# Broadcasting the first pair's running maxima with matmuls, a second home for the second pair's memory results, and new orders on all engines

## The diff under test

For the first pair the DRAM store, the broadcast load and the GpSimd select are gone. TensorE multiplies g_rows by eight selecting matrices (max_sel, built by GpSimd in the tile kt) into the attention tiles (bc), and VectorE adds a mask while it writes the mb tile (sel0). The second pair's memory results go to the tile prob_t, used as um_of[1], instead of um; the wait of ScalarE's u steps and the first pair's pt steps change with it. Dummy matmuls can now be placed anywhere (spare): the lists hold 35 dummies where they held 32. The lists of all six engines and queues are in another order throughout.

```diff
 PLAN tensor, its beginning
-        0.warm.17 0.xt.0.0 0.xt.0.1 0.warm.4 0.xt.1.0 0.xt.1.1 0.gate 1.xt.0.0 0.gsum 1.xt.0.1 1.xt.1.0 1.xt.1.1 1.gate 0.cols 1.gsum 0.sx.0.0
-        0.sx.0.1 0.sx.0.2 0.sx.0.3 0.sx.1.0 0.sx.1.1 0.sx.1.2 0.sx.1.3 0.u.0.0 0.u.0.1 0.u.0.2 0.u.0.3 0.u.1.0 2.xt.0.0 0.u.1.1 0.u.1.2 0.u.1.3
-        2.xt.0.1 2.xt.1.0 1.sx.0.0 1.cols 2.xt.1.1 2.gate 2.gsum 1.sx.0.1 1.u.0.0 1.sx.0.2 1.sx.0.3 1.sx.1.0 1.u.0.1 1.sx.1.1 1.sx.1.2 1.u.0.2 1.u.0.3
+        0.warm.17 0.xt.0.0 0.xt.0.1 0.xt.1.0 0.xt.1.1 0.spare.2 1.xt.0.0 0.gate 1.xt.0.1 1.xt.1.0 0.gsum 1.xt.1.1 1.gate 0.sx.0.0 1.gsum 0.bc.0 0.cols
+        0.bc.1 0.sx.0.1 0.sx.0.2 0.sx.0.3 0.u.0.0 0.sx.1.0 0.u.0.1 0.sx.1.1 0.u.0.2 0.u.0.3 0.sx.1.2 0.u.1.0 0.sx.1.3 0.u.1.1 0.u.1.2 0.u.1.3 1.sx.0.0
+        2.xt.0.0 1.cols 2.xt.0.1 2.spare.14 2.xt.1.0 2.xt.1.1 2.gate 1.u.0.0 1.sx.0.1 2.gsum 1.sx.0.2 1.sx.0.3 1.sx.1.0 1.sx.1.1 1.sx.1.2 1.spare.2
...
 PLAN sync, its beginning
-        0.ldx.0 0.gatec 0.ldx.1 1.ldx.0 0.ldkx.0 0.ldkx.1 1.ldx.1 1.ldkx.0 1.ldkx.1 0.ldvx.0 0.ldvx.1 2.ldx.0 2.ldx.1 0.ms 0.mb.0 0.mb.1 0.vecs 0.ldxr
-        1.ms 1.mb.0 2.ldkx.0 0.ldw.0 2.ldkx.1 1.ldvx.0 1.ldvx.1 1.mb.1 3.ldx.0 0.ldw.1 3.ldx.1 0.ldw.2 3.ldkx.0 2.ldvx.0 2.ms 1.ldxr 3.ldkx.1 2.mb.0
+        0.ldx.0 0.ldx.1 1.ldx.0 1.ldx.1 0.gatec 0.vecs 0.ldkx.0 0.ldkx.1 1.ldkx.0 2.ldx.0 1.ldkx.1 0.ldw.0 2.ldx.1 0.ldxr 0.ldvx.0 1.ldxr 0.ldvx.1
+        1.ms 2.ldkx.0 1.mb.0 1.ldvx.0 2.ldkx.1 0.ldw.1 1.mb.1 1.ldvx.1 3.ldx.0 0.ldw.2 3.ldx.1 3.ldkx.0 2.ldvx.0 3.ldkx.1 2.ldvx.1 2.ms 2.mb.0 2.mb.1
...
+        um_of = [prob_t[:].rearrange("p b k s u q -> p (b k s u q)")[:, 0:G * NH * (DH + 1)].rearrange("p (g h n) -> p g h n", g=G, h=NH)
+                 if p == 1 else um[:] for p in range(PAIRS)]
...
+        max_sel = kt[:].rearrange("p c b i -> p (c b i)")[:, 0:BH * P].rearrange("p (r n) -> p r n", r=BH)
+        max_mask = kt[:].rearrange("p c b i -> p (c b i)")[:, BH * P:BH * P + S]
...
 Banks.free, scores in the attention tiles
-                    wait(self.eng, c_ready, 8 * (p - 1) + NH + h + 1 if p else 0)
+                    if p == 0:
+                        self.eng.wait_ge(sel0_ready, h + 1)
+                    else:
+                        self.eng.wait_ge(c_ready, 8 * (p - 1) + NH + h + 1)
...
 GpSimd
+            def maxsel(p):
+                own.link(pool.memset(kt[:].rearrange("p c b i -> p (c b i)")[:, 0:BH * P + S], 0.0))
+                pool.affine_select(out=max_sel, in_=max_sel, compare_op=ALU.not_equal, fill=1.0, base=2 * F_ROW, pattern=[[1, BH], [0, P]],
+                                   channel_multiplier=-1)
+                pool.affine_select(out=max_mask[:, 0:P], in_=max_mask[:, 0:P], compare_op=ALU.is_ge, fill=MASKED, base=0, pattern=[[1, P]],
+                                   channel_multiplier=-1).then_inc(max_sel_ready, 1)
...
 VectorE
+            def sel0(p, b, k):
+
+                dve.wait_ge(bc_filled, b + 1)
+                rows = attn[b][:, k].rearrange("p (h q) -> p h q", h=2)
+                tile = mb[b][:, 2 * k:2 * k + 2]
+                dve.tensor_tensor(tile[:, :, 0:S], rows, max_mask.unsqueeze(1).broadcast_to([P, 2, S]), ALU.add)
+                dve.tensor_tensor(tile[:, :, S:3 * P], rows[:, :, P:S], max_mask[:, 0:P].unsqueeze(1).broadcast_to([P, 2, P]), ALU.add).then_inc(sel0_ready, 1)
...
-                        ins = dve.scalar_tensor_tensor(out=um[:, g, h, 0:DH], in0=um[:, g, h, 0:DH], scalar=u_mean[:, g, h:h + 1],
+                        ins = dve.scalar_tensor_tensor(out=um_of[p][:, g, h, 0:DH], in0=um_of[p][:, g, h, 0:DH], scalar=u_mean[:, g, h:h + 1],
...
 ScalarE
-                act.wait_ge(sel_ready, 2 * p + b + 1)
+                if p == 0:
+                    act.wait_ge(sel0_ready, 2 * b + h // 2 + 1)
+                else:
+                    act.wait_ge(sel_ready, 2 * p - 1 + b)
...
-                wait(act, x1_ready, 2 * p - 1 + b if p else 0)
-                copy(um[:, b * T:(b + 1) * T, h], src[:].rearrange("p (t n) -> p t n", t=T)[:, :, 0:DH + 1]).then_inc(u_ready, 1)
+                if p > 1:
+                    q = 0 if p == 2 else p - 1
+                    act.wait_ge(x1_ready, 2 * q + b + 1)
+                copy(um_of[p][:, b * T:(b + 1) * T, h], src[:].rearrange("p (t n) -> p t n", t=T)[:, :, 0:DH + 1]).then_inc(u_ready, 1)
...
             def pt(p, b, s):
                 src = bank.filled(("pt", b, s), p)
+                if p == 0:
+                    act.wait_ge(x1_ready, 4)
...
 TensorE
+            def bc(p, b):
+                pe.wait_ge(rows_ready, 1)
+                pe.wait_ge(max_sel_ready, 1)
+                for h in range(NH):
+                    ins = mm(attn[b][:, h // 2, (h % 2) * S:(h % 2 + 1) * S], max_sel[:, b * NH + h], g_rows[:], True, True)
+                ins.then_inc(bc_filled, 1)
...
+            def spare(p, n):
+
+                for _ in range(n):
+                    mm(attn[1][:, 1, 3 * P:4 * P], ident[:], ident[:], True, True)
```

More of the change, by code:

```diff
@@ new lines @@
+        0.bc.1 0.sx.0.1 0.sx.0.2 0.sx.0.3 0.u.0.0 0.sx.1.0 0.u.0.1 0.sx.1.1 0.u.0.2 0.u.0.3 0.sx.1.2 0.u.1.0 0.sx.1.3 0.u.1.1 0.u.1.2 0.u.1.3 1.sx.0.0
+        2.xt.0.0 1.cols 2.xt.0.1 2.spare.14 2.xt.1.0 2.xt.1.1 2.gate 1.u.0.0 1.sx.0.1 2.gsum 1.sx.0.2 1.sx.0.3 1.sx.1.0 1.sx.1.1 1.sx.1.2 1.spare.2
+        1.u.0.1 1.sx.1.3 1.u.0.2 1.u.0.3 1.u.1.0 1.u.1.1 0.nt.0 0.nt.1 1.u.1.2 1.u.1.3 0.v.0 0.k.0 0.q.0 0.k.1 3.xt.0.0 0.v.1 0.k.2 0.v.2 3.xt.0.1
+        0.q.1 3.xt.1.0 0.v.3 2.cols 0.k.3 0.s.0.0 3.xt.1.1 2.sx.0.0 0.s.0.1 3.gate 0.s.1.0 2.sx.0.1 2.u.0.0 1.nt.0 2.sx.0.2 1.nt.1 3.gsum 0.s.1.1
@@ new lines @@
+        1.q.0 1.k.0 1.q.1 0.pt.0.0 1.k.1 0.pt.0.1 1.k.2 0.pt.0.2 1.k.3 2.u.0.1 0.pt.0.3 2.sx.0.3 0.pt.1.0 1.s.0.0 0.pt.1.1 2.sx.1.0 0.pt.1.2 3.cols
+        0.pt.1.3 2.u.0.2 2.sx.1.1 1.s.0.1 0.pv.0 1.s.1.0 0.pv.1 1.s.1.1 2.u.0.3 0.o.0 1.pt.0.0 0.o.1 2.u.1.0 2.sx.1.2 1.v.0 2.u.1.1 2.sx.1.3 1.pt.0.1
+        2.u.1.2 1.pt.0.2 4.xt.0.0 2.u.1.3 1.v.1 1.pt.0.3 4.xt.0.1 1.v.2 1.pt.1.0 1.v.3 3.sx.0.0 1.pt.1.1 4.xt.1.0 1.pt.1.2 4.xt.1.1 1.pt.1.3 1.pv.0
+        1.pv.1 4.gate 1.o.0 3.sx.0.1 1.o.1 3.u.0.0 4.gsum 2.nt.0 3.sx.0.2 2.nt.1 3.u.0.1 3.sx.0.3 3.u.0.2 3.sx.1.0 3.u.0.3 3.sx.1.1 2.q.0 3.u.1.0
@@ new lines @@
+        3.sx.1.2 3.u.1.1 3.sx.1.3 3.u.1.2 2.k.0 3.u.1.3 2.v.0 2.q.1 4.cols 2.k.1 5.xt.0.0 2.v.1 5.xt.0.1 2.v.2 2.k.2 5.xt.1.0 4.sx.0.0 2.s.0.0
+        5.xt.1.1 2.k.3 2.v.3 2.s.0.1 5.gate 2.s.1.0 4.sx.0.1 3.nt.0 4.u.0.0 3.nt.1 5.gsum 2.s.1.1 3.q.0 2.pt.0.0 3.k.0 3.q.1 3.k.1 2.pt.0.1 3.k.2
+        3.s.0.0 2.pt.0.2 3.k.3 2.pt.0.3 4.sx.0.2 2.pt.1.0 3.s.0.1 4.sx.0.3 2.pt.1.1 4.u.0.1 2.pt.1.2 4.sx.1.0 2.pt.1.3 3.s.1.0 2.pv.0 3.s.1.1 2.pv.1
+        4.sx.1.1 4.u.0.2 5.cols 2.o.0 4.u.0.3 2.o.1 4.u.1.0 3.v.0 4.u.1.1 4.sx.1.2 3.pt.0.0 4.sx.1.3 4.u.1.2 3.v.1 4.u.1.3 3.v.2 3.pt.0.1 3.v.3
@@ new lines @@
+        3.pt.0.2 5.sx.0.0 3.pt.0.3 6.xt.0.0 3.pt.1.0 6.xt.0.1 3.pt.1.1 6.xt.1.0 3.pt.1.2 6.xt.1.1 3.pt.1.3 3.pv.0 6.gate 3.pv.1 6.gsum 5.sx.0.1 3.o.0
+        5.u.0.0 3.o.1 5.sx.0.2 5.u.0.1 5.sx.0.3 4.nt.0 5.u.0.2 5.sx.1.0 5.u.0.3 5.sx.1.1 6.cols 4.nt.1 5.u.1.0 5.sx.1.2 5.u.1.1 5.sx.1.3 5.u.1.2 4.k.0
+        5.u.1.3 4.q.0 4.k.1 4.v.0 7.xt.0.0 4.k.2 4.v.1 4.k.3 4.s.0.0 4.q.1 4.v.2 7.xt.0.1 4.s.0.1 4.pt.0.0 4.s.1.0 6.sx.0.0 4.v.3 6.sx.0.1 5.nt.0
+        6.u.0.0 5.nt.1 4.s.1.1 6.sx.0.2 6.u.0.1 5.k.0 7.xt.1.0 5.q.0 6.u.0.2 5.q.1 4.pt.0.1 5.k.1 7.xt.1.1 5.k.2 4.pt.0.2 7.gate 5.s.0.0 6.sx.0.3
@@ new lines @@
+        4.pt.0.3 7.gsum 6.sx.1.0 4.pt.1.0 5.k.3 4.pt.1.1 6.u.0.3 4.pt.1.2 6.sx.1.1 4.pt.1.3 5.s.0.1 4.pv.0 5.s.1.0 4.pv.1 5.s.1.1 6.sx.1.2 4.o.0
+        7.cols 4.o.1 6.u.1.0 5.pt.0.0 5.v.0 6.u.1.1 6.sx.1.3 6.u.1.2 5.pt.0.1 6.u.1.3 5.pt.0.2 5.v.1 5.pt.0.3 5.v.2 5.pt.1.0 5.v.3 5.pt.1.1 7.sx.0.0
+        5.pt.1.2 7.sx.0.1 5.pt.1.3 5.pv.0 5.pv.1 7.sx.0.2 7.u.0.0 5.o.0 7.u.0.1 5.o.1 7.sx.0.3 7.u.0.2 7.sx.1.0 6.nt.0 7.u.0.3 7.sx.1.1 7.u.1.0
+        7.sx.1.2 6.nt.1 7.u.1.1 7.sx.1.3 7.u.1.2 7.u.1.3 6.k.0 6.k.1 6.v.0 6.q.0 6.k.2 6.q.1 6.k.3 6.v.1 6.s.0.0 6.s.0.1 6.v.2 6.v.3 7.nt.0 6.s.1.0
@@ L73 @@
+        7.nt.1 6.pt.0.0 6.s.1.1 6.pt.0.1 6.pt.0.2 7.q.0 7.k.0 7.q.1 6.pt.0.3 7.k.1 6.pt.1.0 7.k.2 6.pt.1.1 7.s.0.0 6.pt.1.2 7.k.3 6.pt.1.3 6.pv.0
+        7.s.0.1 6.pv.1 7.s.1.0 7.v.0 7.pt.0.0 7.s.1.1 7.pt.0.1 7.v.1 7.pt.0.2 7.v.2 7.pt.0.3 7.v.3 7.pt.1.0 6.o.0 7.pt.1.1 6.o.1 7.pt.1.2 7.pt.1.3
+        7.pv.0 7.pv.1 7.o.0 7.o.1
     """,
     "scalar": """
-        0.xq.0 0.xt.0.0 0.xq.1 0.xt.0.1 0.xt.1.0 0.xt.1.1 0.gate 1.xt.0.0 0.gsum 1.xt.0.1 0.lsg 1.xt.1.0 1.xt.1.1 1.gate 0.cols 1.gsum 1.lsg 0.dec.0.0
@@ L96 @@
-        7.nt.1 6.pt.0.0 6.pt.0.1 6.s.1.0 6.s.1.1 7.q.0 7.k.0 6.pt.0.2 6.pt.0.3 7.k.1 6.pt.1.0 6.pt.1.1 7.k.2 7.s.0.0 7.q.1 6.pt.1.2 7.k.3 6.pv.0
-        6.pt.1.3 7.s.0.1 6.pv.1 7.pt.0.0 7.v.0 7.pt.0.1 7.pt.0.2 7.v.1 7.s.1.0 7.v.2 7.pt.0.3 7.s.1.1 7.v.3 7.pt.1.0 7.pt.1.1 7.pt.1.2 7.pt.1.3 7.pv.0
```

(58 more changed lines are left out.)

96 lines of the change are left out of this document (16 added, 80 removed).

## The program it belongs to

```python
log_fg = log_sigmoid(fg)
cs = concatenate([0, cumsum(log_fg)])
log_D = where(causal, cs[s] - cs[t], -inf) + ig[t]
max_log_D = max(log_D, axis=-1)
D = exp(log_D - max_log_D)
C = (q @ k.T / sqrt(dh)) * D
normalizer = maximum(abs(sum(C)), exp(-max_log_D))
hs = (C / (normalizer + 1e-6)) @ v
x = x + x_ln + layernorm_per_head(hs) * scale   # here called x1, then the second block
...
```

## Baseline

| what | value |
|---|---|
| median of 3 runs | 463.97 us (461.82 to 464.65) |
| the profiled execution's own time | 463.59 us |
| its span | 461.8 us |
| TensorE busy | 440.4 us (95%) |
| VectorE, ScalarE, GpSimd busy | 287.9, 296.8, 241.9 us |
| TensorE busy from 100 to 400 us | 299.9 of 300 us |
| TensorE busy from 400 to 462 us | 54.66 of 62 us |
| data moved by the DMA queues | 55.51 MB |

### One profiled run, no edit

The page is one execution under the profiler, slowest core; times in us unless marked ns, Lnnn a source line. Parts: engine busy times, 40 slices in busy tenths (PEclk is TensorE's granted clock), DMA queues, the critical chain, the costliest instruction groups (busy, mean ns, idle before and its releaser), DMA issues.

```text
span 461.8 us, 9161 instructions
## 1 busy us (share of the span) xinstructions
PE 440.4 (95%) x3024; PEld 333.4 (72%) x3024; DVE 287.9 (62%) x845; ACT 296.8 (64%) x805; POOL 241.9 (52%) x414
## 2 busy tenths in 40 slices
...
GB/s 283 271 246 314 322 134 284 12 82 46 1 174 285 45 149 308 33 62 0 47 130 232 143 130 260 69 0 1 1 153 214 1 183 1 3 0 1 1 93 91
DMA packets 49619, 55.51 MB, mean 120 GB/s; under 512 B 2275, under 2 KB 35107, under 8 KB 49572
## 3 DMA queue, kind: packets, MB, share of 16 engines
...
## 4 chain that ended last, share of the span: by engine, by line
PE 86%; DVE 5%; POOL 3%; ACT 3%; issue 1%; DMA 1%; DVEq 0%; ACTq 0%; POOLq 0%
PE gen L795 68%; PE attn L795 8%; PE gen L948 6%; PE gen L806 3%; POOL x_off L426 1%; DVE um L602 1%; DVE stat L534 1%; DMA x_in<-in_x 1%; POOL u_rs L448 1%; ACT x_in L665 1%; DVE ustat L568 1%; ACT n L665 0%; DVE xr L615 0%; PE gen L860 0%; ACT vf L662 0%
## 5 line engine op out<-in xcount | busy, mean ns | idle before, releaser
L492 POOL TENSOR_SCALAR prob<-prob,p_inv 128x256 f32<-128x256 f32 x128 | 61.0, 494 | 96.4 <-DVE p_inv L636 96.4
L631 DVE TENSOR_REDUCE neg_max<-attn 128x4 f32<-128x1024 f32 x32 | 39.0, 1219 | 61.4 <-PE attn L795 61.3
L763 ACT ACTIVATE prob<-attn,neg_max 128x256 f32<-128x256 f32 x128 | 58.9, 488 | 10.9 <-DVE neg_max L631 10.7
L795 PE MATMUL gen<-n,wk 128*128 128x256 f32 (+1 forms) x320 | 62.7, 344 | 0.0
L795 PE MATMUL gen<-wv,n 128*128 128x512 f32 x128 | 60.6, 596 | 0.0
L795 PE MATMUL gen<-vx,mb 128*128 128x129 f32 x384 | 54.4, 284 | 3.2 <-DVE mb L561 2.6
L795 PEld LDWEIGHTS gen<-n,wk 128*128 128x128 f32 x320 | 50.1, 194 | 7.7 <-issue 3.9
L795 PEld LDWEIGHTS gen<-vx,mb 128*128 128x128 f32 x384 | 49.9, 199 | 6.8 <-issue 3.8
L662 ACT ACTIVATE prob_t<-gen 128x512 f32<-128x512 f32 x64 | 37.9, 603 | 19.6 <-PE gen L948 19.2
L561 DVE SCALAR_TENSOR_TENSOR mb<-gen,mb 128x384 f32<-128x384 f32 x56 | 30.5, 552 | 26.5 <-PE gen L795 20.4
L662 ACT ACTIVATE um<-gen 128x258 f32<-128x258 f32 x64 | 24.9, 391 | 33.6 <-PE gen L795 32.8
...
## 6 DMA issues: line engine op xcount, KB each, us to landing
...
```

The costliest lines, as they stand in the source:

```text
L492: ins = pool.tensor_scalar(prob[:, b, s, u], prob[:, b, s, u], p_inv[:, b, j, u, i:i + 1], 1.0, ALU.mult, ALU.mult)
L631: dve.tensor_reduce(neg_max[:, b, j].rearrange("p u i -> p (u i)"), attn[n % 2][:].rearrange("p u (i k) -> p u i k", i=2), AX.X, ALU.max, ...
L763: ins = act.activation(prob[:, b, 2 * j + i, u], attn[n % 2][:, u, i * S:(i + 1) * S], ACT.Exp, bias=neg_max[:, b, j, u, i:i + 1], accum_o ...
L795: return pe.matmul(dst, lhs, rhs, start=first, stop=last, skip_group_check=True)
```

## On the chip

New time over old: 0.9941, so faster.

The changed kernel takes 460.8 us (median of 5, 460.06 to 460.95) against 463.97 us (461.82 to 464.65, now also of 5); the ratio is 0.9941, with a 95% interval of 0.9919 to 0.9963. By that ratio it is about 2.7 us faster (the medians lie 3.2 us apart): a real gain, and under 1%. Its profiled execution took 460.95 us, with a span of 459.1 us.

A forecast was written before the change was run, and what follows sets the result against it. TensorE sets the end: 4 to 7 us of idle and slow clock recovered, about 2 us of TensorE work added, so 2 to 5 us net; 464.0 minus about 3.7 gives 460.3 us, range 454.5 to 465.5.

The forecast's parts named there:

- TensorE's idle time and low clock in the first 100 us as the only source: TensorE, first 100 us: only its 14 us idle and the clock lost beside them can gain; 4 to 7 us recovered.
- The first decay 4.5 us earlier: First pair: masked rows about 2 us after 21 us, so first decay near 23.5 instead of 28.1 us.
- The matmuls of the broadcast at 1.7 us: First pair's broadcast on TensorE: eight 128x256 matmuls at 0.21 us each add 1.7 us.
- The mask adds at 3.5 us: First pair on VectorE: eight adds cost 3.5 us, estimated from the 0.55 us of a 384-wide operation.
- VectorE as the cap on what an earlier start brings: 36 to 50 us: VectorE, 13.6 of 14 us busy, limits the gain to 4.5 us minus about 2 of adds.
- The second pair freed from the first's residual: Second pair's memory results no longer wait for the first pair's residual, whose scaling ends at 47.1 us; no separate size.
- The later reordering with nothing to win: Later stretch: reordering gains nothing, as TensorE is full there, almost never idle from 100 us until the tail.

## Afterwards

### Why the prediction was right in direction and size, and where its steps missed

Main cause. The kernel got 2.7 us faster by two effects that need each other: the new lists, the fixed orders of steps on all engines, gain over 4 us of TensorE's time between 80 and 100 us, and the first pair's maxima, brought to all partitions by matmuls, keep the same lists from losing some 5 us before that. The table shows how much useful TensorE work each kernel has started by a given time. It is an estimate from the traces: each matmul record at the mean spacing of its shape from 100 to 400 us, without dummies and broadcast, 423.7 us in all for every kernel.

| kernel | by 80 us | by 100 us | by 400 us | time |
|---|---|---|---|---|
| before | 56.4 | 70.7 | 369.6 | 463.97 |
| changed | 56.0 | 74.8 | 371.4 | 460.8 |
| changed, the DRAM trip put back | 51.6 | 70.6 | 366.2 | 465.24 |
| new lists alone | 51.1 | 70.3 | 366.6 | 466.67 |
| broadcast and second home in the old lists | 51.8 | 66.3 | 365.0 | 467.94 |

At 80 us the changed kernel is not ahead at all: what its first pair gains there goes into the broadcast itself (3.9 us), a later start and ten more dummies by then (2.4 us). From 80 to 100 us the three kernels with the new lists do 18.8 to 19.2 us of useful work, the two with the old lists 14.3 and 14.5 us. With the DRAM trip alone put back TensorE stood 6.7 us in one wait for the first combined tile, and was busy for 12.7 us from 20 to 40 us instead of 18.9; the kernel was 4.4 us slower. Neither half gained by itself: the new lists without broadcast, second home and dummies cost 0.78% or 3.6 us against the kernel before, broadcast and second home in the old lists 1.1%. In these three runs the replaced steps were placed by hand, so they don't bound what lists made for either half could reach.

TensorE's idle time and low clock in the first 100 us as the only source: right in place, and the total came out partly by luck. The idle time there fell by 3.3 us, and the share of busy time lost to the low clock by 3.2 us, 6.5 us in all; the prediction had put 4 to 7 us. But the added TensorE work was 3.9 us of broadcast and 0.7 us of dummies, where the prediction had about 2 us. By its own sum that leaves 1.9 us, or 462.1 us. Two terms that it did not have made up for this. By 100 us the kernel was 4.1 us ahead and not 1.9: the other 2.2 us are matmuls that stood closer together while TensorE counts as busy (a remainder, not traced further). Behind 100 us it lost 1.4 us again, which leaves 2.7. The predicted total of 460.3 us is 0.5 us off the measured 460.8.

The first decay 4.5 us earlier: this step failed. It started at 27.5 us instead of 28.1 us, 0.6 us earlier, and the first combined tile 1.6 us earlier. VectorE's timeline of the changed kernel shows where the rest went (start, length, operation, idle before):

```profile
22.28 0.68 DVE L576 TENSOR_TENSOR_SCAN g_rows<-g_rows 8x256 f32<-8x256 f32 x1
23.00 0.41 DVE L578 TENSOR_TENSOR g_rows<-gz,g_rows 8x256 f32<-8x256 f32 x1
23.98 1.29 DVE L555 BATCH_NORM_STATS2 stat<-x_in 128x6 f32<-128x512 f32 x2 [0.57 <-DMA x_in<-in_x]
...
26.34 0.69 DVE L585 TENSOR_TENSOR mb<-attn,kt 128x512 f32<-128x512 f32 x1
```

The maxima themselves are ready at 23.0 us instead of 20.5 us. Part of that, 0.6 us, was the new step at the head of GpSimd's list, which builds the selecting matrices: three operations of 1.17, 1.10 and 0.29 us hold the first scaling of x from 5.8 to 7.3 us. With that step alone moved the maxima were ready at 22.4 us and the first combined tile came 1.1 us earlier; the other 1.9 us of the maxima's delay were not isolated. (In the old lists the same step at the head went with maxima 2.1 us later.) Then the broadcast of one sequence takes 2.0 us, and statistics and gates of other pairs stand ahead of the mask add. The prediction counted the way from the maxima on and took their own time as unchanged.

The matmuls of the broadcast at 1.7 us: mis-sized, 3.9 us measured. The price per record, 0.21 us, was right to within 0.03 us; but one float32 matmul is two records, so eight are sixteen. The error weighed little: with the DRAM trip back, TensorE stood idle in that stretch for longer than the matmuls take. The mask adds at 3.5 us were too low: four pairs of 0.68 and 0.41 us are 4.4 us. That is what the prediction's own row gives, as the eight adds are 384 elements wide on average and 8 x 0.55 = 4.4.

VectorE as the cap on what an earlier start brings: not shown. VectorE is busy for 13.84 us of 14 from 36 to 50 us. But with the first combined tile another 1.1 us earlier, TensorE's useful work was 1.0 us ahead of the changed kernel's at 100 us and level with it at 400 us (single traces, which differ by 0.5 us with the same steps). The end moved by 0.3 us, which is not resolved.

The second pair freed from the first's residual: the mechanism was right. With the second pair's memory results back in the tile that all pairs share TensorE waited 2.3 us for the copy into it, its clock fell to 0.50 behind it, and the kernel took 462.44 us; the prediction had no number of its own for it.

The later reordering with nothing to win: half right. Past 160 us nothing was won: 3.0 us of TensorE idle came in, and the lead in useful work fell from 4.0 us at 160 us to 1.8 us at 400 us; with a better last stretch the kernel ended 2.7 us ahead. Kernels that went over to the old lists at 96 or at 153 us stalled where the lists meet (466.11 and 466.49 us), so no run has the gain without this loss. But the lists won over 4 us between 80 and 100 us, which the prediction counted only as part of the clock's 0.94; this is where the whole lead arose. There the kernel before had GpSimd caught in a tiny operation, from its timeline, VectorE's rows beside it:

```profile
73.52 5.45 POOL L426 TENSOR_SCALAR x_off<-mv 128x2 f32<-128x2 f32 x1
```

```profile
70.43 4.29 DVE L602 SCALAR_TENSOR_TENSOR um<-um,u_mean,on_row 128x128 f32<-128x128 f32 x16
74.64 4.28 DVE L615 SCALAR_TENSOR_TENSOR xr<-um,u_rs,xr 128x128 f32<-128x128 f32 x16
```

and in the changed kernel

```profile
73.91 0.18 POOL L440 TENSOR_SCALAR x_off<-mv 128x2 f32<-128x2 f32 x1
```

The operation mostly takes about 0.19 us. Before, it lasted until VectorE's 32 operations with two SBUF inputs had ended at 78.9 us. The scaling of x, which stands behind it and behind two selects and two scalings of the residual, came late (at 83.0 us), TensorE waited 1.9 us for it behind seven dummies (1.7 us), and its clock fell to 0.50 at 86 us, which cost 1.6 us more. These 5.2 us, less the 0.6 us that TensorE idles there in the changed kernel, are about what the new lists gain. That the lists gain it is shown by the table; that this one operation is the reason is argued, as no run moves it alone in the old lists. The old lists with broadcast and second home show the same 5.45 us and the same 0.91 of the clock from 80 to 100 us; none of the six kernels with the new lists throughout shows more than 0.41 us for this line. By the Trainium skill, "SBUF — State Buffer", section "SBUF: two separate sides", a VectorE operation with two SBUF inputs and a GpSimd operation that reads SBUF exclude each other at a shared port pair, and "the other fully blocks". The trace agrees: 5.45 us, ending 0.05 us behind VectorE's run. It also goes the other way: in the changed kernel eight such VectorE operations took 3.91 us from 77.67 us, beside GpSimd's work, and 2.19 us from 73.96 us.
